# Moving the experts of chunk 6 from the last linear-attention turn to the slot-ordered stage

## What was changed

`EARLY` goes from 7 to 6. Turn 1 then carries no experts and is written as a hardware loop of one round, turns 2 to 7 carry chunks 0 to 5, and the experts of chunk 6 join the slots. The list of slots is new as a whole, from 1,027 to 1,061 slots, with other banks too. Besides the slots of pass 6, what moves is where the second pass stands: `expert44` to `expert47` (chunk 3 of it) stood behind the last `score_exp` and now stand ahead of it. The diff, with the start of both lists and the stretch around the last `score_exp`:

```diff
@@ -30,7 +30,7 @@
-EARLY = NC - 1
+EARLY = NC - 2
@@ -282,108 +282,111 @@
         order_text = """
-            stats7 moments7 soft_stats2 rsqrt7 soft_moments2 soft_turn1@5 qk0@0 qk_bias0 v0@4 normalize7 soft_stats3
-            soft_rsqrt2 soft_copy1 turn_norm7@1 qk1@5 copy_norm7 cos0 soft_normalize2 low_norm7 sin0 soft_turn2@6
-            route7@1 rot_add0 v1@2 pads0 expert28@3 high0 soft_copy2 low0 soft_moments3 soft_stats4 high1 qk2@6
...
-            exponent76 weigh44 exponent77 clear76 soft_base4 clear77 mix_two10 score_exp78@0 score_exp79@2
-            exponent78 expert44@6 mix41 locate11 copy_mixed9 exponent79 clear78 weigh45 clear79 weigh46 weigh47
-            project9@4 sums7 gelu42 outs7@2 expert45@1 gelu43 name11 divide7 mix42 turn_out4@0 turn_out5@5 copy_out4
-            turn_out6@3 mix43 out4@0 expert46@2 copy_out5 soft_residual4 stats12 soft_base5 moments12 bias44 out5@5
-            rsqrt12 gelu44 expert47@6 bias45 shares11 normalize12 copy_out6 soft_residual5 bias46 residual9 stats13
-            turn_norm12@0 out6@3 turn_mixed10@2 turn_out7@4 gelu45 copy_norm12 low_norm12 moments13 bias47 route12@0
-            expert48@1 rsqrt13 soft_base6 base10 logits12 mix_two11 choose12 locate12 gelu46 mix45 expert49@5 mix46
...
+            qk0@1 stats6 base6 moments6 stats7 soft_stats2 rsqrt6 v0@0 qk_bias0 soft_moments2 soft_turn1@2
+            normalize6 soft_rsqrt2 soft_copy1 turn_norm6@3 soft_stats3 moments7 v1@5 qk1@2 sin0 copy_norm6 cos0
+            low_norm6 rot_add0 expert24@4 pads0 high0 soft_normalize2 low0 expert25@6 qk_bias1 high1 pads1 v_bias0
+            expert26@1 low1 bias24 cos1 sin1 route6@3 stack0@0 v_bias1 rsqrt7 stack1@2 logits6 keep0 soft_turn2@4
+            choose6 expert27@5 bias25 locate6 soft_copy2 rot_add1 normalize7 keep1 soft_moments3 name6 turn_norm7@0
...
+            score_exp77@0 weigh44 exponent77 clear76 score_exp78@2 clear77 score_exp79@0 exponent78 weigh45 outs6@6
+            exponent79 clear78 divide6 clear79 weigh46 weigh47 project10@5 sums7 gelu47 outs7@1 residual10 divide7
+            turn_out4@1 mix47 turn_out5@4 base11 copy_out4 out4@1 turn_out6@5 soft_residual4 copy_out5
+            turn_mixed11@2 copy_mixed11 out5@4 stats12 soft_base5 moments12 rsqrt12 project11@2 copy_out6
+            soft_residual5 turn_out7@3 out6@5 soft_base6 normalize12 turn_norm12@0 copy_norm12 low_norm12 stats13
+            route12@0 moments13 soft_residual6 expert48@6 logits12 rsqrt13 choose12 stats14 locate12 expert49@4
...
```

More of the change, by code:

```diff
@@ L284, in hybrid_block @@
         order_text = """
-            stats7 moments7 soft_stats2 rsqrt7 soft_moments2 soft_turn1@5 qk0@0 qk_bias0 v0@4 normalize7 soft_stats3
-            soft_rsqrt2 soft_copy1 turn_norm7@1 qk1@5 copy_norm7 cos0 soft_normalize2 low_norm7 sin0 soft_turn2@6
-            route7@1 rot_add0 v1@2 pads0 expert28@3 high0 soft_copy2 low0 soft_moments3 soft_stats4 high1 qk2@6
-            v_bias0 qk_bias1 pads1 soft_rsqrt3 low1 logits7 v_bias1 bias28 sin1 stack0@4 choose7 stack1@0 keep0
-            soft_normalize3 stack2@1 cos1 keep1 expert29@5 soft_moments4 rot_add1 keep2 v2@2 stack3@3 casts0 locate7
@@ L290, in hybrid_block @@
[L290 to L344, removed]
@@ L345, in hybrid_block @@
-            exponent44 bias35 choose9 stats11 score_exp45@2 score_max63@0 read_max63 moments11 exponent45 weigh26
-            locate9 score_exp46@2 score_exp47@0 exponent46 expert37@5 name9 divide4 stage12 mix33 exponent47 clear46
-            clear47 rsqrt11 score_max64@2 gelu34 score_max65@0 turn_max12@4 copy_max12 read_max64 weigh27 read_max65
-            score_max66@2 gelu35 read_max66 score_exp48@0 weigh28 exponent48 bias36 stage13 score_max67@2 expert38@4
-            read_max67 clear48 score_exp49@0 turn_max13@6 exponent49 score_exp50@2 exponent50 clear49 score_exp51@0
@@ L350, in hybrid_block @@
-            exponent51 bias37 mix34 mix35 clear50 score_max68@2 copy_max13 gelu36 score_max69@0 read_max68 clear51
-            shares9 turn_mixed8@5 weigh29 read_max69 score_max70@2 weigh30 read_max70 gelu37 copy_mixed8
-            score_exp52@0 exponent52 score_max71@2 expert39@6 read_max71 bias38 score_exp53@2 score_max72@0
-            exponent53 turn_norm10@4 read_max72 project8@5 copy_norm10 mix_two9 score_exp54@2 low_norm10
-            score_max73@0 exponent54 weigh31 read_max73 route10@4 sums5 score_exp55@2 score_max74@0 exponent55
@@ L355, in hybrid_block @@
-            weigh32 read_max74 mix37 stage14 residual8 score_exp56@2 score_exp57@0 exponent56 weigh33 exponent57
-            score_max75@2 expert40@5 gelu38 bias39 read_max75 score_max76@0 score_exp58@2 read_max76 bias40 logits10
-            expert41@6 gelu39 exponent58 score_max77@0 weigh34 read_max77 normalize11 score_exp59@2 score_exp60@0
-            exponent59 turn_max14@4 expert42@5 choose10 mix38 locate10 mix39 exponent60 score_exp61@2 copy_max14
-            score_max78@0 exponent61 weigh35 gelu40 score_max79@2 base9 clear60 clear61 name10 read_max78 bias41
@@ L360, in hybrid_block @@
-            score_exp62@0 weigh36 read_max79 gelu41 expert43@6 exponent62 bias42 stage15 turn_max15@4 score_exp63@2
-            bias43 outs5@5 copy_max15 clear62 exponent63 score_exp64@0 turn_norm11@6 exponent64 clear63
-            score_exp65@2 weigh37 exponent65 copy_norm11 clear64 score_exp66@0 clear65 turn_mixed9@4 low_norm11
-            divide5 exponent66 score_exp67@2 shares10 weigh38 exponent67 weigh39 score_exp68@0 route11@6 sums6
-            score_exp69@2 exponent68 weigh40 exponent69 score_exp70@0 outs6@5 exponent70 score_exp71@2 divide6
@@ L365, in hybrid_block @@
-            logits11 weigh41 exponent71 choose11 score_exp72@0 score_exp73@2 exponent72 weigh42 exponent73
-            score_exp74@0 exponent74 score_exp75@2 weigh43 exponent75 clear74 score_exp76@0 clear75 score_exp77@2
-            exponent76 weigh44 exponent77 clear76 soft_base4 clear77 mix_two10 score_exp78@0 score_exp79@2
-            exponent78 expert44@6 mix41 locate11 copy_mixed9 exponent79 clear78 weigh45 clear79 weigh46 weigh47
-            project9@4 sums7 gelu42 outs7@2 expert45@1 gelu43 name11 divide7 mix42 turn_out4@0 turn_out5@5 copy_out4
@@ L370, in hybrid_block @@
-            turn_out6@3 mix43 out4@0 expert46@2 copy_out5 soft_residual4 stats12 soft_base5 moments12 bias44 out5@5
-            rsqrt12 gelu44 expert47@6 bias45 shares11 normalize12 copy_out6 soft_residual5 bias46 residual9 stats13
-            turn_norm12@0 out6@3 turn_mixed10@2 turn_out7@4 gelu45 copy_norm12 low_norm12 moments13 bias47 route12@0
-            expert48@1 rsqrt13 soft_base6 base10 logits12 mix_two11 choose12 locate12 gelu46 mix45 expert49@5 mix46
-            name12 normalize13 gelu47 expert50@0 mix47 expert51@6 bias48 shares12 bias49 gelu48 soft_residual6
@@ L375, in hybrid_block @@
-            turn_norm13@1 copy_mixed10 turn_mixed11@5 bias50 copy_norm13 project10@2 low_norm13 copy_out7 gelu49
-            stats14 route13@1 residual10 out7@4 expert52@0 base11 moments14 mix_two12 bias51 logits13 gelu50 mix49
-            rsqrt14 soft_base7 choose13 mix50 gelu51 normalize14 expert53@3 expert54@6 locate13 mix51 name13 bias52
-            shares13 expert55@2 bias53 gelu52 soft_residual7 gelu53 bias54 stats15 copy_mixed11 turn_norm14@3
-            turn_mixed12@1 copy_norm14 project11@5 moments15 low_norm14 bias55 rsqrt15 mix_two13 route14@3
@@ L380, in hybrid_block @@
-            residual11 expert56@6 logits14 gelu54 mix53 expert57@0 choose14 mix54 locate14 copy_mixed12 gelu55
-            normalize15 mix55 expert58@5 name14 bias56 turn_norm15@4 shares14 base12 expert59@2 bias57 gelu56 bias58
-            turn_mixed13@0 gelu57 copy_norm15 low_norm15 bias59 route15@4 mix_two14 logits15 expert60@2 choose15
-            gelu58 mix57 locate15 expert61@5 project12@1 expert62@3 gelu59 mix58 name15 mix59 shares15 residual12
-            bias60 bias61 copy_mixed13 gelu60 turn_mixed14@6 expert63@4 gelu61 bias62 project13@0 bias63 base13
@@ L385, in hybrid_block @@
-            mix_two15 residual13 gelu62 mix61 base14 copy_mixed14 mix62 project14@6 gelu63 mix63 residual14
-            turn_mixed15@2 base15 copy_mixed15 project15@2 residual15
+            qk0@1 stats6 base6 moments6 stats7 soft_stats2 rsqrt6 v0@0 qk_bias0 soft_moments2 soft_turn1@2
+            normalize6 soft_rsqrt2 soft_copy1 turn_norm6@3 soft_stats3 moments7 v1@5 qk1@2 sin0 copy_norm6 cos0
+            low_norm6 rot_add0 expert24@4 pads0 high0 soft_normalize2 low0 expert25@6 qk_bias1 high1 pads1 v_bias0
@@ new lines, in hybrid_block @@
+            expert26@1 low1 bias24 cos1 sin1 route6@3 stack0@0 v_bias1 rsqrt7 stack1@2 logits6 keep0 soft_turn2@4
+            choose6 expert27@5 bias25 locate6 soft_copy2 rot_add1 normalize7 keep1 soft_moments3 name6 turn_norm7@0
+            gelu24 soft_rsqrt3 qk2@4 bias26 copy_norm7 high2 low2 shares6 soft_normalize3 low_norm7 stack2@2
```

(94 more changed lines are left out.)

## What the kernel has to compute

```python
x = x + lightning_attn(layernorm(x), wq, wk, wv, wo)   # 16 heads of 128, 4 K/V heads, decaying state, rope
x = x + ffn(layernorm(x), router_w, ..., out_b)         # 8 experts 256x256, top 2, gelu, then out_w
x = x + softmax_attn(layernorm(x), Wq, ..., bo)         # 16 heads of 16, causal, rope
x = x + ffn(layernorm(x), router_w, ..., out_b)         # the same experts again

def ffn(x, ...):
    gates = top2_softmax(x @ router_w + router_b)       # [tokens, 8]
    expert_out = gelu(x @ expert_w[e] + expert_b[e])    # for all 8 experts
    return (sum_e gates[:, e] * expert_out[e]) @ out_w + out_b
```

## The kernel as it stood

| | before |
|---|---|
| time, median of 3 runs (lowest to highest) | 578.43 us (577.53 to 583.06) |
| the profiled execution: its own time, its span | 581.73 us, 580.0 us |
| granted TensorE clock, mean over the span | 0.988 |
| TensorE busy (PE) | 543.9 us, 94% |
| VectorE busy (DVE) | 385.3 us, 66% |
| ScalarE busy (ACT) | 291.3 us, 50% |
| GpSimd busy (POOL) | 227.0 us, 39% |
| TensorE in the chain that ended last | 75% |
| VectorE in the chain that ended last | 12% |

### One profiled run, no edit

One profiled execution on the slowest core, in us unless ns is written; L12 is line 12 of the kernel. 1 busy time (PEld: TensorE's weight loads), 2 busy tenths in 40 slices (PEclk: granted clock), 3 DMA queues, 4 the chain that ended last, 5 costly groups with the idle time before them and its releaser, 6 DMA issues.

```text
span 580.0 us, 9253 instructions
## 1 busy us (share of the span) xinstructions
PE 543.9 (94%) x3032; PEld 366.4 (63%) x3032; DVE 385.3 (66%) x858; ACT 291.3 (50%) x540; POOL 227.0 (39%) x367
## 2 busy tenths in 40 slices
PE   4789999999999999999999998999889999999995
PEld 3447687687687777776877665556435554446774
DVE  4756646556546465566454689878878798825996
ACT  4554514405334235154133374478466778896553
POOL 2615507216246064072271674243223213134753
PEclk9999999999999999999999998899999999999998
DMA  8940000000000000000012000000000000000001
GB/s 258 406 167 1 1 0 2 1 1 1 2 1 0 1 1 2 0 2 2 0 55 73 20 0 2 3 3 3 2 2 2 1 2 2 11 2 1 20 11 36
DMA packets 7950, 15.89 MB, mean 27 GB/s; under 512 B 1376, under 2 KB 5088, under 8 KB 7392
## 3 DMA queue, kind: packets, MB, share of 16 engines
q1 hardware_dynamic: 7904, 15.31, 7.4%
HBM read 14.12 MB, written 1.05 MB: 26 GB/s over the span
## 4 chain that ended last, share of the span: by engine, by line
PE 75%; DVE 12%; issue 4%; ACT 2%; POOL 2%; DMA 2%; SPq 1%; DVEq 0%; POOLq 0%; ACTq 0%
PE banks L1064 10%; PE banks L966 8%; PE banks L968 7%; PE banks L967 7%; PE banks L1049 5%; PE banks L960 5%; PE banks L1032 5%; PE banks L1268 5%; DVE max_part L1597 5%; PE banks L1051 4%; PE banks L1040 4%; PE banks L1248 4%; PE banks L1224 3%; PE banks L1024 2%; DMA intra_sb<-in_intra 2%
## 5 line engine op out<-in xcount | busy, mean ns | idle before, releaser
L1597 DVE TENSOR_REDUCE max_part<-banks 128x2 f32<-128x256 f32 (+2 forms) x96 | 89.1, 954 | 22.9 <-PE banks L1234 14.3
L905 ACT ACTIVATE exps<-banks 128x1024 f32<-128x1024 f32 (+1 forms) x80 | 73.6, 940 | 33.1 <-PE banks L1248 32.2
L787 ACT ACTIVATE gelus<-biased 128x512 f32<-128x512 f32 x64 | 39.8, 630 | 59.0 <-DVE biased L1444 53.5
L1064 PE MATMUL banks<-wo_sb,oT 128*128 128x256 f32 x256 | 59.0, 380 | 0.0
L966 PE MATMUL banks<-expert_high,moe_xnT 128*128 128x512 f32 x128 | 55.7, 435 | 0.0
L1064 PEld LDWEIGHTS banks<-wo_sb,oT 128*128 128x128 f32 x256 | 47.7, 191 | 9.6 <-issue 4.3
L1444 DVE TENSOR_TENSOR biased<-banks,expert_bias 128x512 f32<-128x512 f32 x64 | 43.4, 684 | 14.6 <-PE banks L968 14.3
L681 POOL TENSOR_SCALAR_AFFINE_SELECT exps<-exps 128x256 f32<-128x256 f32 (+1 forms) x48 | 23.8, 501 | 74.5 <-ACT exps L905 74.3
L570 POOL TENSOR_TENSOR q_rot<-rot_c,rot_s 128x512 f32<-128x512 f32 x32 | 42.5, 1329 | 24.9 <-DVE rot_c L1352 20.9
L1455 DVE SCALAR_TENSOR_TENSOR mixed<-gelus,gates,mixed 128x256 f32<-128x256 f32 x96 | 46.1, 530 | 6.9 <-ACT mixed L796 6.5
L1405 DVE SCALAR_TENSOR_TENSOR state<-state,banks 128x128 f32<-128x128 f32 x112 | 24.7, 283 | 39.0 <-PE banks L1051 36.7
(11 more groups left out here) (158 smaller groups left out, 1172.0 us busy)
## 6 DMA issues: line engine op xcount, KB each, us to landing
wq_raw<-in_wqT SPq DMA_DIRECT2D x4, 512.0 KB, 8.3
expert_raw<-in_expert_w SPq DMA_DIRECT2D x1, 2048.0 KB, 13.2
wo_sb<-in_woT SPq DMA_DIRECT2D x1, 2048.0 KB, 16.4
wkv_raw<-in_wkvT SPq DMA_DIRECT2D x2, 512.0 KB, 4.8
intra_sb<-in_intra SPq DMA_DIRECT2D x1, 1024.0 KB, 9.9
expert_bias<-in_expert_b SPq DMA_DIRECT2D x1, 1024.0 KB, 13.8
out<-xs SPq DMA_DIRECT2D x8, 128.0 KB, 1.7
xs<-in_x SPq DMA_DIRECT2D x1, 896.0 KB, 11.0
```

The source lines that it names most:

```text
L905: act.activation(exps[:, i % EXPS, :, 0:n * len(pairs)], home("score_exp", i)[:, :, 0:n * len(pairs)], ACT.Exp).then_inc(exp_done, 1)
L1064: last = pe.matmul(bank[LIN["y"]][:, 0:D], oT[:, h, :], wo_sb[:, h, :], start=(h == 0), stop=(h == H - 1))
L1597: last = dve.tensor_reduce(max_part[:, u, :, k, t % TILES], scores[:, :, at:at + n], AX.X, ALU.max)
```

## On the chip

New time over old: 1.0204, so slower.

| | before | after |
|---|---|---|
| time, median (lowest to highest) | 578.38 us (577.53 to 583.06) | 592.25 us (591.90 to 592.63) |
| ratio to before, 95% interval | | 1.0204 (1.0172 to 1.0235) |
| the profiled execution: time, span | 581.73, 580.0 us | 592.17, 590.4 us |
| TensorE busy, idle in the span | 543.9, 36.1 us | 545.7, 44.7 us |
| mean granted clock | 0.988 | 0.988 |

The kernel became about 2% slower. The two medians of the table stand at 1.024, above the ratio on record; against the medians that the kernel before had beside the later runs (580.36 and 580.91 us), 592.25 us is 1.020. The profiled execution of before lies 3.4 us above its median, so the two traces differ by 10.4 us, less than the medians do. At the same mean clock TensorE worked 1.8 us more and stood idle 8.6 us more: most of the loss is waiting.

The account below looks back on a forecast made before the run. TensorE was taken to bound the kernel, with no work removed: 578.4 + 2.5 (turn 1) + 3 (behind the last exponentials) - 4 (clock and filled idle) = 580 us, between 570 and 590.

Parts of the forecast that it names:

- No change in work: Whole kernel: the change removes no TensorE work; four expert pieces, 5.9 us, leave turn 1 and join the later stage.
- Turn 1 at +2.5 us: Turn 1: losing its expert filler leaves TensorE idle, estimated at +2.5 us with the loop of one round inside it.
- +3 us behind the last exponentials: Last sums to chunk 12's experts: pieces 44 to 47 no longer cover the chain, an estimated +3 us of idle.
- -4 us from the clock and filled idle: Later stage: early expert passes may keep TensorE busy; half the half-clock loss and some filled idle count as -4 us.
- The way to slower that was named, 590 us: VectorE stretches the softmax stage's start, the uncovered chain brings a second half-clock stretch: about 590 us; chance of slower 0.28.

## Afterwards

### Why the prediction was wrong

The forecast was 580 us, made of no change in work, +2.5 us for turn 1, +3 us behind the last exponentials and -4 us from a better clock and filled waits later. The kernel took 592.25 us against 578.38. By the traces, the miss of 12.3 us is nearly all in three places: 5.3 us in the -4 us, in whose stage idle rose by 1.3 us; 3.45 us in the drain, the stretch behind the last expert piece, which had no term; and 3.3 us in the start, since the -4 us were read from an execution of 581.73 us and taken off a median of 578.4.

- **The main cause: expert work left places where it hid TensorE's waits and went where it hid too few.** TensorE's idle time rose from 36.1 to 44.7 us, 8.6 of the 10.4 us between the two traces: 2.6 us in turn 1, 1.3 us up to the last exponential, 5.1 us behind it (and 0.35 us less in turn 0). The turns gave up 6.5 us of TensorE work for 3.9 us of time; the stage behind them took 12.3 us more work and 13.5 us more time; the end of the kernel gave up 3.4 us and got 1.7 us longer. Not all of it is missing filler: 1.7 us of the idle at the end come of a new order of slots in the drain.
- **No change in work: nearly right.** TensorE's busy time rose by 1.8 us, and about as much comes from matmuls at half clock in the longer drain.
- **Turn 1 at +2.5 us: right.** Its idle rose by 2.6 us, most of it two waits of 1.0 us for VectorE's state update that an expert piece had covered. With the new list but the pass put back into the turns, their idle is 1.95 us again instead of 4.56. The size was taken from turn 0's end and put down in part to loading; in fact 2.2 of the 2.46 us of idle there are the same wait for the state update.
- **+3 us behind the last exponentials: right for the chain, and a cost beside it was missed.** Between the last weighted sums and chunk 12's experts idle rose from 0.23 to 2.47 us, and in the expert passes behind it by 0.9 us. With the old list put back from the first exponential on, the whole end idles 7.13 us, as before (7.25), instead of 12.34. The missed cost is the drain, 10.10 to 13.55 us: the new list puts the residual of chunk 13 behind VectorE's last mix, and TensorE's next two steps wait for it. With five slots of the drain put back the last stage took 52.41 instead of 55.24 us and the kernel 588.53 instead of 592.25.
- **-4 us from the clock and filled idle: the step that failed.** The stretch at half clock that stood at 354 to 372 us is gone, but others came (granted 0.72 and 0.73 at 384 and 450 us, and a longer one in the drain), and the mean clock is 0.988 both times. Idle between the turns and the last exponential was to fall and rose, from 12.90 to 14.18 us: it fell only up to the first exponential, from 4.56 to 3.72 us. Why it rose behind that was not isolated. The stretch was also worth less than counted. The kernel before ran at mean clocks from 0.974 to 0.996; from 0.996 (span 576.2 us) to 0.974 (584.4 us) it spent 25.8 us more at half clock (2 x 0.026 x 584.4 less 2 x 0.004 x 576.2) and took 8.2 us longer, 0.32 us for each, and from 0.996 to 0.984 (581.0 us) it is 0.34. At 0.32 the 8.5 us at half clock from 354 to 366 us (2 x 0.21 x 6 and 2 x 0.50 x 6) cost an estimated 2.7 us, where the forecast counted 4. And at 0.996 there are 4.6 us at half clock in the whole span, when the drain of the traced execution alone has 4.0 (2 x 0.20 x 10.10): in the fastest executions there was little to win.
- By the Trainium skill, page "TensorE: Matmul & The Clock Gate", section "Terms", the penalty of throttled time is that time multiplied by (1 - K/N), with K of every N clock pulses passed, so a half at half rate. The 0.32 to 0.34 us measured here are less; the measurement decides.
- **The way to slower that was named, 590 us: the number was near, the mechanism was not.** VectorE was to stretch the start of the softmax stage; the first exponential came 47.9 us behind the turns, 51.6 before. The uncovered chain was to bring a second stretch at half clock; the clock stayed at 1.00 in it, and the time at half clock that was added near the end stands in the drain (4.0 to 7.9 us).

Undoing the move doesn't undo the loss. With the new list and seven passes in the turns the kernel took 595.35 us: up to the first exponential it has 8.06 us of idle without the filler of chunk 6, instead of 3.72. With six passes in the turns and the old list from the exponentials on it took 587.85 us, the best of the variants that keep the move. With the new list and only the old list's end, or with two pieces moved back behind the sums, the stage of the exponentials lost its filler in turn: from about 475 us on it took 61.56 and 60.31 us instead of 59.33, with less work. In the kernel before, expert pieces stand among the exponentials until 508 us, and the 30.4 us from 496 us to the last exponential have 0.69 us of idle; with the old end alone no piece stands in the last 40.3 us, and they have 5.60. That fits missing filler, but the places of the pieces were not varied by themselves. Still open is whether there is a list with which the move pays: by their ratios all that were run with it are 1.15 to 2.1% slower than the kernel before.

### What to carry to other kernels

Price a moved block of filler twice: by its work where it lands, and by the waits that it uncovers where it stood, read from the stage with and without it. Here a pass with 6.5 us of TensorE work was worth 3.9 us in the turns, 0.4 us at the head of one list and 12.2 us at the head of another, where one wait alone took 6.5 us. When a whole order is rewritten, follow the last few microseconds engine by engine: one residual placed behind a mix made the last stage 2.8 us longer.
